# Expert-choice FFN: scores from unscaled rows, mean taken off by a second matmul, early broadcasts; inner norms with plain copies

### Which function is being tuned?

```python
x = L0_attn_x                                   # (8, 256, 128)
x = x + 0.5 * _L0_ffn_ref(_layernorm(x), ...)   # top-2 of 8 experts and a shared one
x = x + _L0_attn_ref(_layernorm(x), ...)        # 4 blocks, each with two inner norms _ln(x, s, b)
x = x + 0.5 * _L0_ffn_ref(_layernorm(x), ...)
x = x + 0.5 * _L1_ffn_ref(_layernorm(x), ...)
x = x + _L1_attn_ref(_layernorm(x), ...)
x = x + 0.5 * _L1_ffn_ref(_layernorm(x), ...)

def _layernorm(x, axis=-1, eps=1e-05):
    return (x - mean(x)) / sqrt(var(x) + eps)

def _ln(x, s, b):                               # the inner norms of _L0_attn_ref
    return (x - m) * rsqrt(v + LN_EPS) * s + b

def _L1_ffn_ref(x, gate_w, w1, w2):             # expert choice
    k = int(EXPERT_CAPACITY * t / e)            # 64 tokens for each of 8 experts
    scores = einsum('ntd,ed->nte', x, gate_w)
    probs = softmax(scores, axis=-1)
    g, m = top_k(probs.transpose(0, 2, 1), k)
    xin = x[batch_idx, m]
    h = gelu(einsum('nekd,edf->nekf', xin, w1))
    h = einsum('nekf,efd->nekd', h, w2)
    return zeros.at[batch_idx, m].add(g[..., None] * h)
```

### What was edited?

In FFN1 TensorE multiplies the rows `x` by the identity as soon as they are updated, and adds the broadcast mean times a negative identity (`nident`) to the same PSUM bank when it is known. The scores come from this `xT`, without `rstd`; DVE takes the maximum off and multiplies by `rstd` ahead of the exponential, in one operation for each half. `xs` is made on DVE from `x`. The broadcasts of all pairs are issued ahead of the first expert matmul, those of the first pair one expert at a time, each to a bank of its own. In the inner norms the copy to `xT` is plain, and DVE multiplies by `s` and by the broadcast `rstd` in one operation. The numbers of spare matmuls in FFN1 change: 14 / 14 / 11 / 4 / 2 (norm, softmax, rank, gather, up) become 4 + 2 + 1 / 14 / 3 / 2 / 0.

```diff
@@ SPARE
-"ffn1_norm": 14, "ffn1_softmax": 14, "ffn1_rank": 11, "ffn1_gather": 4, "ffn1_up": 2
+"ffn1_norm": 4, "ffn1_rows": 2, "ffn1_columns": 1, "ffn1_softmax": 14, "ffn1_rank": 3, "ffn1_gather": 2
@@ TensorE, ffn1
                 spare(SCAT, "ffn1_norm")
-                for t in HALVES:
-                    columns(n, t)
-                for t in HALVES:
-                    scales(n, t)
-                for t in HALVES:
-                    pe.wait_ge(z_ready[t], turned_at(n) + 1)
-                    ins = pe.matmul(ps[:, SP[0], t * EXP:(t + 1) * EXP], z[:, half(t)], cols[:, COL_GW:COL_GW + EXP], start=True, stop=True)
+                if call == 0:
+                    pe.wait_ge(nident_ready, 1)
+                for t in HALVES:
+                    pe.wait_ge(rows_ready, HT * call + t + 1)
+                    pe.matmul(ps[:, ln_bank(n)[t], 0:P], x[:, t, :], ident[:], start=True, stop=False, skip_group_check=True)
+                    if t == 0:
+                        spare(DOWN, "ffn1_rows")
+                for t in HALVES:
+                    pe.wait_ge(var_ready, HT * n + t + 1)
+                    pe.matmul(ps[:, ln_bank(n)[t], 0:P], mv[:, t, 0:1].broadcast_to([P, P]), nident[:], start=False, stop=True,
+                              skip_group_check=True).then_inc(zT_ready, 1)
+                spare(DOWN, "ffn1_columns")
+                for t in HALVES:
+                    pe.wait_ge(xT_done, HT * turned_at(n) + t + 1)
+                    ins = pe.matmul(ps[:, SC, t * EXP:(t + 1) * EXP], xT[:, half(t)], cols[:, COL_GW:COL_GW + EXP], start=True, stop=True)
                 ins.then_inc(sc_ready, 1)
...
+                def spread_one(k):
+
+                    for t in HALVES:
+                        ins = pe.transpose(ps[:, SP0[k], half(t)], prb[:, t, k:k + 1].broadcast_to([P, P]), ident[:])
+                    ins.then_inc(spread_ready, 1)
...
-                spread(0)
+                spread_one(0)
+                spread_one(1)
                 spread(1)
+                spread(2)
                 spare(DOWN, "ffn1_rank")
                 gather_one(0)
+                spread(3)
                 spare(DOWN, "ffn1_gather")
                 gather_one(1)
-                spread(2)
-                spare(DOWN, "ffn1_up")
                 for c in range(PAIRS):
                     up(c)
                     if c + 1 < PAIRS:
                         gather(c + 1)
-                    if c + 3 < PAIRS:
-                        spread(c + 3)
                     gates_turned(c)
@@ ScalarE
-            def turned_columns(n, s=None):
+            def turned_columns(n):
...
-                    if s is None:
-                        act.copy(xT[:, half(t)], ps[:, ln_bank(n)[t], 0:P]).then_inc(xT_done, 1)
-                    else:
-                        act.activation(xT[:, half(t)], ps[:, ln_bank(n)[t], 0:P], ACT.Identity, scale=s).then_inc(xT_done, 1)
+                    act.copy(xT[:, half(t)], ps[:, ln_bank(n)[t], 0:P]).then_inc(xT_done, 1)
...
@@ ScalarE, ffn1
-                for t in HALVES:
-                    act.wait_ge(root_ready, HT * n + t + 1)
-                    act.activation(xs[:, t, :], xn[:, t, :], ACT.Identity, scale=rstd[:, t:t + 1]).then_inc(xs_done, 1)
@@ VectorE, normal (by is the scale s of an inner norm, None in an outer one)
-                    ins = dve.tensor_tensor(to[:, half(t)], xT[:, half(t)], ps[:, scale_bank(n)[t], 0:P], ALU.mult)
+                    if by is None:
+                        ins = dve.tensor_tensor(to[:, half(t)], xT[:, half(t)], ps[:, scale_bank(n)[t], 0:P], ALU.mult)
+                    else:
+                        ins = dve.scalar_tensor_tensor(out=to[:, half(t)], in0=xT[:, half(t)], scalar=by, in1=ps[:, scale_bank(n)[t], 0:P],
+                                                       op0=ALU.mult, op1=ALU.mult)
@@ VectorE, ffn1
-                statistics(n, x, EPS_OUT, last)
-                normal(n)
+                statistics(n, x, EPS_OUT, last, None, rows=call)
+                for t in HALVES:
+                    dve.wait_ge(var_ready, HT * n + t + 1)
+                    dve.wait_ge(root_ready, HT * n + t + 1)
+                    dve.tensor_scalar(xs[:, t, :], x[:, t, :], mv[:, t, 0:1], rstd[:, t:t + 1], ALU.subtract, ALU.mult).then_inc(xs_done, 1)
...
                 own.did(dve.tensor_reduce(smx[:], scores, AX.X, ALU.max))
+                dve.wait_ge(root_ready, HT * (n + 1))
                 own.wait()
-                dve.tensor_tensor(sc[:], scores, smx[:, :, None].broadcast_to(full), ALU.subtract).then_inc(sub_done, 1)
+                for t in HALVES:
+                    dve.tensor_scalar(sc[:, t, :], scores[:, t, :], smx[:, t:t + 1], rstd[:, t:t + 1], ALU.subtract, ALU.mult).then_inc(sub_done, 1)
...
+                for e in range(2):
+                    dve.wait_ge(spread_ready, G + e + 1)
+                    ranks(e, ps[:, SP0[e], 0:SEQ])
+                    ones_placed(e, 1)
+                for c in range(1, PAIRS):
+                    dve.wait_ge(spread_ready, G + c + 2)
                     for k in range(2):
-                        e = 2 * c + k
...
+                        ranks(2 * c + k, ps[:, SP[c], k * SEQ:(k + 1) * SEQ])
+                    ones_placed(2 * c, 2)
```

More of the change, by code:

```diff
@@ L93, in turned_at, with scaled_at @@
     return n if n < ln2(NBLK - 1) else n - 1
+def scaled_at(n):
+    return turned_at(n) if n <= LN_FFN1 else turned_at(n) - 1
 LN_EXP, GELU_TANH, GELU, SILU = "natural_log_exp_and_others", "gelu_apprx_tanh_and_others", "gelu_and_others", "silu_and_others"
 SPARE = {"start": 8, "ffn0_norm": 7, "ffn0b_norm": 26, "ffn0_columns": 4, "attn0_norm": 5, "attn0_exp": 10,
-         "attn0_inverse": 4, "attn0_norm1_0": 11, "attn0_norm1_1": 10, "attn0_norm1_2": 10, "attn0_norm1_3": 14, "attn0_norm2": 4, "ffn1_norm": 14, "ffn1_softmax": 14, "ffn1_rank": 11,
-         "ffn1_gather": 4, "ffn1_up": 2, "attn0_scaled1": 4, "attn0_scaled2": 4, "attn0_turned": 2, "attn1_norm": 10, "attn1_columns": 4}
+         "attn0_inverse": 4, "attn0_norm1_0": 11, "attn0_norm1_1": 10, "attn0_norm1_2": 10, "attn0_norm1_3": 14, "attn0_norm2": 4, "ffn1_norm": 4, "ffn1_rows": 2, "ffn1_columns": 1, "ffn1_softmax": 14, "ffn1_rank": 3,
+         "ffn1_gather": 2, "attn0_scaled1": 4, "attn0_scaled2": 4, "attn0_turned": 2, "attn1_norm": 10, "attn1_columns": 4}
 SPARE_WIDTH = 2 * P
@@ L141, in macaron @@
         ident_b = sb("ident_b", [P, P], BF16)
+        nident = sb("nident", [P, P])
         warm = sb("warm", [P, SPARE_WIDTH], BF16)
@@ L246, in macaron @@
         var_ready, root_ready, xn_ready = sem("var_ready"), sem("root_ready"), sem("xn_ready")
+        nident_ready, rows_ready = sem("nident_ready"), sem("rows_ready")
         xT_done, scale_ready, xs_done = sem("xT_done"), sem("scale_ready"), sem("xs_done")
@@ L266, in macaron @@
         sc_ready, sub_done, sce_done, prb_ready = sem("sc_ready"), sem("sub_done"), sem("sce_done"), sem("prb_ready")
-        spread_ready, ranked = sem("spread_ready"), sem("ranked")
+        spread_ready = sem("spread_ready")
         oh_done, gated_done, gT_ready, gT_done = sem("oh_done"), sem("gated_done"), sem("gT_ready"), sem("gT_done")
@@ L311, in columns @@
             def columns(n, t):
-                pe.wait_ge(xn_ready, HT * turned_at(n) + t + 1)
+                pe.wait_ge(xn_ready, HT * scaled_at(n) + t + 1)
                 pe.transpose(ps[:, ln_bank(n)[t], 0:P], xn[:, t, :], ident[:]).then_inc(zT_ready, 1)
@@ L322, in normal @@
                 for t in HALVES:
-                    pe.wait_ge(z_ready[t], turned_at(n) + 1)
+                    pe.wait_ge(z_ready[t], scaled_at(n) + 1)
             def spare(bank, wait):
@@ L449, in attn0 @@
                     pe.wait_ge(wb_loaded[b], 16)
-                    pe.wait_ge(z_ready[0], turned_at(n) + 1)
+                    pe.wait_ge(z_ready[0], scaled_at(n) + 1)
                     kq(b, 0, 0, False)
-                    pe.wait_ge(z_ready[1], turned_at(n) + 1)
+                    pe.wait_ge(z_ready[1], scaled_at(n) + 1)
                     kq(b, 0, 1, True).then_inc(qkv_ready, 1)
@@ L481, in attn0 @@
                     spare_gap(SPARE["attn0_scaled1"])
-                    pe.wait_ge(z_ready[0], turned_at(ln1(b)) + 1)
+                    pe.wait_ge(z_ready[0], scaled_at(ln1(b)) + 1)
                     turned(z1, 0)
                     spare_gap(SPARE["attn0_turned"])
-                    pe.wait_ge(z_ready[1], turned_at(ln1(b)) + 1)
+                    pe.wait_ge(z_ready[1], scaled_at(ln1(b)) + 1)
                     for k in range(FT):
@@ L500, in ffn1 @@
             def ffn1(call, n):
-                SP, XI, UP, DOWN, GT, SCAT = (0, 1), 2, (3, 4), 5, 6, 7
+                SC, SP0, SP, XI, UP, DOWN, GT, SCAT = 0, (3, 4), (None, 0, 1, 7), 2, (3, 4), 5, 6, 7
                 XF = (XI, GT)
@@ L514, in ffn1 @@
                 pe.wait_ge(prb_ready, call + 1)
+                def spread_one(k):
+                    for t in HALVES:
```

(77 more changed lines are left out.)

### Where does the old version spend its time?

The page is one execution under the profiler, slowest core; times in us unless marked ns, Lnnn a source line. Parts: engine busy times, 40 slices in busy tenths (PEclk is TensorE's granted clock), DMA queues, the critical chain, the costliest instruction groups (busy, mean ns, idle before and its releaser), DMA issues.

```text
span 207.1 us, 4190 instructions; the slowest of 8 cores (204.9 to 207.1 us)
## 1 busy us (share of the span) xinstructions
PE 195.9 (95%) x1627; PEld 165.2 (80%) x1627; DVE 106.0 (51%) x397; ACT 91.6 (44%) x196; POOL 34.5 (17%) x76
## 2 busy tenths in 40 slices
PE   7699999999999999999899999999989998899994
PEld 4599997887867768779699997899866567689983
DVE  3495645563643652652675556880056931569200
ACT  2444423647657666566222244143444264442330
POOL 6077412022021021120300002140020000203100
PEclk9998887799999999999999999999999999999999
DMA  5999999500000000000000000000000000000000
GB/s 117 282 288 335 331 353 326 214 2 0 3 0 0 5 0 0 0 3 0 0 0 3 2 3 0 0 3 0 0 3 2 0 5 3 0 0 3 0 3 25
DMA packets 3158, 11.98 MB, mean 58 GB/s; under 512 B 449, under 2 KB 961, under 8 KB 2881
## 3 DMA queue, kind: packets, MB, share of 16 engines
q1 hardware_dynamic: 3138, 11.71, 17.9%
HBM read 11.58 MB, written 0.13 MB: 57 GB/s over the span
## 4 chain that ended last, share of the span: by engine, by line
PE 78%; DVE 9%; ACT 5%; DMA 3%; issue 3%; SPq 1%; DVEq 0%
PE ps L328 10%; PE ps L374 8%; PE ps L552 7%; PE ps L564 4%; PE ps L492 3%; PE ps L363 3%; PE ps L487 3%; PE ps L365 3%; PE ps L364 3%; DMA w<-w_in 3%; PE ps L434 3%; PE ps L581 2%; PE ps L431 2%; PE ps L418 2%; PE ps L314 2%
## 5 line engine op out<-in xcount | busy, mean ns | idle before, releaser
L1255 POOL TENSOR_TENSOR rstd<-mv,mhalf 128x1 f32<-128x1 f32 x28 | 15.0, 549 | 127.3 <-DVE mv L934 127.3
L328 PE MATMUL ps<-ident_b 128*128 128x256 bf16 x263 | 35.1, 278 | 0.0
L328 PEld LDWEIGHTS ps<-ident_b 128*128 128x128 bf16 x263 | 25.8, 102 | 6.1 <-issue 2.5
L781 ACT ACTIVATE wide<-ps 128x512 f32<-128x512 f32 x18 | 10.7, 595 | 22.6 <-PE ps L365 21.8
L374 PE MATMUL ps<-w,wide 128*128 128x128 f32 x144 | 20.3, 289 | 0.1
L363 PE MATMUL ps<-z_high,w_high 128*128 128x256 f32 x64 | 20.0, 312 | 0.3 <-DVE w_low L1026 0.3
L374 PEld LDWEIGHTS ps<-w,wide 128*128 128x128 f32 x144 | 18.8, 203 | 0.4 <-DVE wide L977 0.3
L977 DVE TENSOR_TENSOR wide<-wide,ps 128x512 f32<-128x512 f32 x18 | 12.3, 686 | 12.2 <-ACT wide L781 11.0
L365 PE MATMUL ps<-z_high,w_low 128*128 128x256 f32 x64 | 18.6, 290 | 0.0
L364 PE MATMUL ps<-z_low,w_high 128*128 128x256 f32 x64 | 18.5, 290 | 0.0
L552 PE MATMUL ps<-xin,w 128*128 128x64 f32 x128 | 15.6, 275 | 0.0
(11 more groups left out here) (190 smaller groups left out, 378.0 us busy)
## 6 DMA issues: line engine op xcount, KB each, us to landing
w<-w_in SPq DMA_DIRECT2D x2, 2048.0 KB, 26.1
w<-w_in SPq DMA_DIRECT2D x9, 384.0 KB, 9.1
wb<-wb_in SPq DMA_DIRECT2D x4, 768.0 KB, 15.6
wa<-wa_in SPq DMA_DIRECT2D x1, 256.0 KB, 16.9
rope<-rope_in SPq DMA_DIRECT2D x1, 256.0 KB, 18.4
x<-x_in SPq DMA_DIRECT2D x1, 128.0 KB, 2.7
x_out<-x SPq DMA_DIRECT2D x1, 128.0 KB, 1.8
cols<-cols_in SPq DMA_DIRECT2D x1, 32.0 KB
```

What stands on the lines that cost most here:

```text
L328: pe.matmul(ps[:, bank, 0:SPARE_WIDTH].rearrange("p (n c) -> p n c", c=P), ident_b[:], ident_b[:, None, :].broadcast_to([P, SPARE_WIDTH // ...
L781: act.activation(gate[:, e % 2, :], ps[:, UPG[e % 2], :], ACT.Silu).then_inc(silu_done, 1)
L1255: pool.tensor_tensor(rstd[:, t:t + 1], mv[:, t, 1:2], mhalf[:, t:t + 1], ALU.pow).then_inc(root_ready, 1)
```

### What were the times without the change?

| what | before |
|---|---|
| time, median of 3 runs | 207.62 us (207.5 to 208.63) |
| the profiled execution: time, span | 208.93 us, 207.1 us |
| PE, DVE, ACT, POOL busy | 95%, 51%, 44%, 17% |
| ACT copy `xT` L753, plain, 128x128 | 265 ns |
| ACT copy `xT` L755, scaled, 128x128 | 367 ns |
| DVE product `z` L956, 128x128 | 287 ns |
| DVE scalar_tensor_tensor L1172 (scalar 0.5), L1008 (a scalar for each row), 128x128 | 285 ns, 345 ns |
| DVE bn_stats L932, bn_aggr L934 in FFN1 | 295 ns, 187 ns |
| spare matmuls L328 | 263, 35.1 us busy |
| expert matmuls of the first FFN1, L552 and L564 | 7.8 us, 4.4 us busy |

### Faster or slower?

New time over old: 0.9874, so faster.

| | before | after |
|---|---|---|
| time, median of 4 runs | 207.75 us (207.5 to 208.63) | 205.74 us (205.0 to 222.66) |
| ratio | | 0.9874, 95% interval 0.9842 to 0.9906 |
| the profiled execution: time, span | 208.93 us, 207.1 us | 205.0 us, 203.3 us |
| spare matmuls | 263, 35.1 us busy | 225, 31.2 us busy |

In the run of 222.66 us the cores of one die had a granted clock of 0.86 to 0.97, and the ratio leaves that run out (the median of the other three is 205.52 us). The kernel became 1.3% faster, 2.6 us with an interval of 2.0 to 3.3.

What follows compares the result with a forecast made beforehand. The prediction took one long dependent sequence, bound by hops from the residual update to FFN1's first expert matmul, as the limit. 207.6 - 3.1 (two FFN1 calls at 1.55) - 0.3 (inner norms) = 204.2; with slack, 204.5 us, range 203.3 to 206.2.

Steps and rivals of the forecast that it cites:

- That the path, and not TensorE's busy share, sets the time around FFN1: Around FFN1: hops from the residual update to the first expert matmul bind, no engine's busy time; fillers make PE look full.
- The broadcasts: FFN1's ranking: 0.2 us before the first comparison, 0.65 before the first expert matmul, 0.05 later; 0.9 us less per call.
- The later 0.05: FFN1, fourth pair's spread leaves: 0.05 us less, the rest hidden by the copy of xin that the next matmul needs.
- The norm: FFN1, from x's row update to the scores, 2.6 us before: fewer operations and hops, about 0.8 us less per call.
- The subtraction: FFN1's softmax: two small operations for one, and xs rows on DVE ahead of the score reduction; 0.15 us taken back.
- The inner norms: Seven inner norms: plain copies save 0.1 us each, the product with a scalar per row returns half; 0.3 us in all.
- The clock: Ahead of FFN1: fewer fillers idle TensorE, its clock drops, expert matmuls run some 4 us at half speed; 208.6 us; slower 0.05.

### Why was the prediction right in the whole and wrong in the size of three terms?

The main cause of the gain is that FFN1's broadcasts of the probabilities are issued early, ahead of the first expert matmul, in place of filler matmuls. With that part alone (and 5 fillers, matmuls whose results nobody reads, for 17 around it) the kernel took 205.93 us, ratio 0.9912 (0.9886 to 0.9939); with the new norm and scores of FFN1 alone the ratio was 0.9965 (0.9941 to 0.9989); with the inner norms of the attention blocks alone 1.0012 (0.9982 to 1.0042). In the traces of the second FFN1, from the end of the update of x ahead of the norm to the start of the last update of x, the early broadcasts alone are worth 0.84 us and the norm and scores alone 0.25, together 1.09, and the whole change is worth 1.10. In the first FFN1 these three are 0.84, 0.29 and 1.15. That makes 2.25 us in all, against the 2.6 (2.0 to 3.3) of the measured times. I forecast 204.5 us, from a sum of 204.2, with a range of 203.3 to 206.2. The median was 205.74, in the range, and 1.2 us above the forecast. In the traces the two calls of FFN1 gave 0.85 us less than the sum has and the inner norms 0.3 less.

Point by point:

- *That the path, and not TensorE's busy share, sets the time around FFN1* was right. TensorE ran 38 fewer fillers of about 0.1 us each, and the time fell by what the chain of waits lost.
- *The broadcasts, 0.9 us per call* (0.2 ahead of the first comparison, 0.65 of transposes and fillers ahead of the first expert matmul, 0.05 later) was right within 0.06: 0.22 + 0.66 with the whole change, 0.84 at the end of the stage in both calls with this part alone. Of the 0.65, the profile of the kernel before puts 0.44 us on four transposes and 0.22 on two fillers behind them; no run removed these fillers alone. The later 0.05 came to nothing: with the last pair's broadcasts gone from between two expert stages the next pair's matmuls started only 0.08 us sooner behind the first pair's, since TensorE then waits for ScalarE's copy of `xin`, and at the end of the stage none of that was left.
- *The norm, 0.8 us less from x's update to the scores' maximum* was mis-sized: 0.63 in the second FFN1 (from 2.63 to 2.00 us) and 0.68 in the first (from 2.56 to 1.88). The term had the new matmul on the mean start when the mean was ready. In the second FFN1 TensorE was still behind with fillers and the rows' own matmul: with 1 filler for 6 there, 0.12 us came back (1.88). In the first FFN1 the same edit gave nothing back (1.89 for 1.88), so the queue cost time in one of the two calls, and what is short of 0.8 beyond it no run accounts for.
- *The subtraction, 0.15 us back* was the step that failed. The 0.15 is about the length of one more operation of the old kind (0.17 us). From the start of the maximum to that of the exponential it went from 0.42 to 0.80 us, 0.38 more. A mean tensor_scalar here takes 282 ns, where the one tensor_tensor over 128x16 took 175. With one subtraction in its place, and `rstd` left out, 0.31 us came back up to the first comparison. So the norm and scores bring 0.25 and 0.29 us in the two calls, not 0.65 each: this accounts for 0.76 of the 0.85 us by which two calls fell short, and the broadcasts (0.84 for 0.9 in each) for the rest.
- *The inner norms, 0.3 us in all* (seven times 0.05 is 0.35) came to nothing. A plain copy takes 265 ns for 367, but the second half's product could start only 0.05 us earlier, and it takes 347 ns for 287. From the centred rows to the next matmul's weights the trace shows 2.87 us against 2.86 before; with the scale left out it was 2.82. I had the copy's 0.1 arrive whole at DVE and gave half of it back there; only half arrived, and the longer product used it up.
- *The clock* did not fall with the fewer fillers, the way to slower that I named: the stretches of both calls of FFN1 have a granted clock of 1.00, the full 2.4 GHz, before and after.

The profiled spans, 207.1 and 203.3 us, overstate the change. 1.6 us of their difference was there at 57.6 us, where of the changed parts only two of the seven inner norms had run. The profiled core of before had a granted clock of 0.80 from 15 to 41 us, while the weights were loading, and the one after the change 1.00; that this made the 1.6 us is not shown, as cores at 1.00 reach the first inner norm between 39.9 and 41.7 us in one execution. With the inner norms alone changed, a core at 0.999 came to the last update of x ahead of the first FFN1 at 122.73 us, where that core of before came at 124.85.

On the prices of a scalar for each row: the Trainium skill, page "ScalarE: Activation LUTs", section "What ACT_TABLE_LOAD costs", says that each [128,1] pointer operand, a scalar for each row, adds about 93 ns to an ACTIVATE. The trace comes near it: 265 ns for the plain copy, 367 for the ACTIVATE with the scale, 102 more. The page "VectorE: DVE Perf Modes", section "The TRN2 errata", of the Trainium skill gives (N + 151) / 0.96 ns for an fp32 tensor_tensor that adds N columns. By that rule one of 128 columns takes an estimated 291 ns, and the trace has 287 for the product `z`; one of 16 columns takes an estimated 174, and the trace has 175 for the subtraction.

### What carries over to other kernels?

Where a chain of short operations sets the time, price an operation by its own form and number of scalar operands, not by its size: one over 16 columns took 0.17 us, and two over 8 columns with two scalars each took 0.48. Moving work out of the queue just ahead of the first consumer, and the fillers behind it, paid in full (0.66 us for a forecast of 0.65), since fillers stood where it went; moving a factor from one engine's short operation to another's paid nothing. Read a stage in each of its calls: fewer fillers gave 0.12 us back in one call of FFN1 and nothing in the other. Compare profiles from fixed points of the same stage at the same clock: the spans said 3.8 us, the stages 2.25.

### What did the hardware show that I had not expected?

- DVE's tensor_scalar with two scalars for each row: 282 ns for 128x8 out of PSUM, 346 ns for 128x128 in SBUF, where one with one scalar took 278 ns for the 128x128 (the median over all norms of before, about 270 for the first half and 310 for the second). A scalar_tensor_tensor over 128x128 took 343 ns with a scalar for each row and 283 with a constant, 60 ns for that scalar.
- A copy that is 0.1 us shorter let the product behind it start only 0.05 earlier: 1.54 us after the centred rows before, 1.49 after. Part of that is that the wait behind the plain copy is longer (the product starts 0.07 us behind the plain copy's end, and 0.04 behind the scaled one's).
- Between the maximum and the subtraction 0.28 us pass from start to start in each kernel with the new norm, with either form of the subtraction, and 0.21 in the kernels with the old one. This is open.
